# A counted loop over six middle batches, written out as straight code on every engine

### Which function is being tuned?

```python
# x (8, 1024, 256), adj (1024, 1024) of zeros and ones, 0.4 % of them ones
def L0(x, W, a, beta, mask):                       # graph attention
    h = einsum('bnc,cf->bnf', x, W)
    s1, s2 = h @ a[:F, 0], h @ a[F:, 0]
    e = leaky_relu(s1[:, :, None] + s2[:, None, :], 0.2) * mask
    att = softmax(e, axis=2)
    return elu(einsum('bij,bjf->bif', att, h) + beta * h)

def L1(x, adj, weight, bias):                      # graph convolution
    dis = where(deg > 0, rsqrt(deg), 0)            # deg = adj.sum(axis=1)
    norm_adj = adj * dis[:, None] * dis[None, :]
    return einsum('nm,bmo->bno', norm_adj, x @ weight) + bias

x = layernorm(x + L0(x, W0, a, beta, adj))
x = layernorm(x + L1(x, adj, W1, bias))
```

### What does the change do?

The counted loops are gone. `steps` runs through all 76 steps as straight code, and SyncE does the same with its rounds. The operations, their order on each engine, the buffers and the semaphores are as before; the counts waited for are now constants everywhere.

```diff
-            for g in range(-T // 2, T):
+            for g in range(-T // 2, (B + 1) * T):
                 step(g // T, g // T // 2, g // T % 2, g % T)
-            with eng.Fori(0, (B - 2) // 2) as i:
-                for b, half, u in ((i * 2 + 1, i, 1), (i * 2 + 2, i + 1, 0)):
-                    for t in range(T):
-                        step(b, half, u, t)
-            for b in (B - 1, B):
-                for t in range(T):
-                    step(b, b // 2, b % 2, t)
...
             for q in range(PAIRS):
                 load_x(1, 1, q)
-            with sp.Fori(0, (B - 4) // 2) as i:
-                round_(i * 2 + 1, i, 1)
-                round_(i * 2 + 2, i, 0)
-            for b in range(B - 3, B + 1):
+            for b in range(1, B + 1):
                 round_(b, (b - 1) // 2, b % 2)
```

### Where does the old version spend its time?

How to read it: one execution, slowest core, us unless ns; L and a number is a source line. 1 busy time by engine, 2 the same in 40 slices (tenths; PEclk the granted TensorE clock), 3 DMA queues, 4 the chain that set the end, 5 groups by cost and what they waited for, 6 DMA issues and landing times. The chain is left out here.

```text
span 559.0 us, 11432 instructions
## 1 busy us (share of the span) xinstructions
PE 490.9 (88%) x3416; PEld 448.8 (80%) x3416; DVE 467.0 (84%) x1138; ACT 415.4 (74%) x771; POOL 451.0 (81%) x752
## 2 busy tenths in 40 slices
PE   3377698999999999699999999699999999799974
PEld 3277676888989899598988899598988899688954
DVE  5989987989898988689899988789899988798726
ACT  2557677787987878488887878588887878797742
POOL 0158998897999889787989889797999889887963
PEclk9658899999999999799999999899999999999988
DMA  7921222010003101301014101301013001200102
GB/s 237 390 97 59 75 76 67 29 39 21 37 37 118 39 20 41 117 26 34 19 39 134 39 20 40 118 24 35 19 39 134 1 20 40 94 1 2 52 25 76
DMA packets 16919, 35.35 MB, mean 63 GB/s; under 512 B 2000, under 2 KB 2128, under 8 KB 16848
## 3 DMA queue, kind: packets, MB, share of 16 engines
q1 hardware_dynamic: 16848, 34.48, 17.6%
HBM read 26.08 MB, written 8.39 MB: 62 GB/s over the span
## 5 line engine op out<-in xcount | busy, mean ns | idle before, releaser
L742 PE MATMUL bank_att<-h_hi,pt_hi 128*128 128x256 f32 x512 | 149.5, 292 | 11.2 <-DVE pt_lo L684 11.2
L742 PE MATMUL bank_att<-h_hi,pt_lo 128*128 128x256 f32 x512 | 146.7, 286 | 0.0
L742 PE MATMUL bank_att<-h_lo,pt_hi 128*128 128x256 f32 x512 | 146.6, 286 | 0.0
L742 PEld LDWEIGHTS bank_att<-h_hi,pt_hi 128*128 128x128 f32 x512 | 99.0, 193 | 20.3 <-DVE pt_lo L684 10.1
L742 PEld LDWEIGHTS bank_att<-h_lo,pt_hi 128*128 128x128 f32 x512 | 99.2, 194 | 0.3
L742 PEld LDWEIGHTS bank_att<-h_hi,pt_lo 128*128 128x128 f32 x512 | 99.1, 194 | 0.0
L601 DVE SCALAR_TENSOR_TENSOR score<-score 128x1024 f32<-128x1024 f32 x64 | 85.4, 1334 | 3.2 <-ACT score L509 2.1
L770 PE MATMUL bank_acc<-adjT_hi,x1s_hi 128*128 128x512 f32 x256 | 79.5, 425 | 8.9 <-DVE gt_lo L568 5.5
L684 DVE TENSOR_TENSOR pt_lo<-bank_pt,pt_hi 128x512 fp32r<-128x512 f32 x128 | 82.0, 680 | 2.0 <-ACT pt_hi L494 2.0
L857 PE MATMUL bank_pt<-ident,prob 128*128 128x128 f32 x512 | 69.4, 280 | 15.8 <-DVE prob L592 11.2
L484 ACT ACTIVATE elu<-bank_att,per_row 128x256 f32<-128x256 f32 x64 | 30.4, 475 | 69.7 <-PE bank_att L742 59.4
(11 more groups left out here) (118 smaller groups left out, 1192.2 us busy)
## 6 DMA issues: line engine op xcount, KB each, us to landing
xT_sb<-xT_d SPq DMA_DIRECT2D x32, 256.0 KB, 2.6
x<-x_d SPq DMA_DIRECT2D x32, 256.0 KB, 3.7
out_d<-x SPq DMA_DIRECT2D x32, 256.0 KB, 2.0
adj_sb<-adj_d SPq DMA_DIRECT2D x8, 512.0 KB, 6.7
x<-adjT_d SPq DMA_DIRECT2D x8, 512.0 KB, 3.8
s2b<-W_d SPq DMA_DIRECT2D x1, 256.0 KB, 3.1
s2b<-a_d SPq DMA_DIRECT2D x1, 256.0 KB, 4.9
score<-W_d SPq DMA_DIRECT2D x1, 256.0 KB, 5.0
```

The costliest lines, as they stand in the source:

```text
L742: mm = pe.matmul(bank, lhs[l](p), rhs[r](p), start=first and j == 0, stop=last and j == len(passes) - 1, skip_group_check=skip)
```

### How fast was the old version?

| what | before |
|---|---|
| time, median of 3 runs (lowest to highest) | 560.44 us (560.34 to 563.06) |
| span of the profiled execution | 559.0 us |
| instructions in the profile | 11432 |
| PE busy / PEld busy | 490.9 us (88%) / 448.8 us (80%) |
| DVE busy | 467.0 us (84%) |
| POOL busy / ACT busy | 451.0 us (81%) / 415.4 us (74%) |
| DMA queues for instructions | q8: 35 packets, 0.57 MB; q14: 36 packets, 0.29 MB |
| HBM read and written | 26.08 MB and 8.39 MB, 62 GB/s over the span |

### What was predicted before the run?

The prediction took PE and DVE to share the limit in the middle batches, through the chain PE, ACT, DVE. Returns 11.0 us, exit 1 us and constant waits 1 us made 13 us off 560.4 us: 547.5 us, range 543 to 552 us.

### Did it help?

Run time went down by 2.4%.

| | before | straight code |
|---|---|---|
| time, median | 560.39 us | 547.58 us |
| span of the profiled execution | 559.0 us | 545.4 us |
| ratio, 95% interval | | 0.9764 (0.9728 to 0.98) |
| instructions in the profile | 11432 | 10466 |

The page of the straight kernel, its first lines, the slices and the DMA queues.

What follows compares the result with a forecast made beforehand.

Steps and rivals of the forecast that it cites:

- two returns of the loop: Heads of batches 3 and 5: first return 4.35 + 1.78 us, second 4.10 + 0.79 us, together 11.0 us saved.
- the exit: Leaving the loop after its last trip: estimated at 1 us saved, as the pipeline already drains there.
- waits with constants: Semaphore waits with constants instead of register arithmetic: may give about 1 us more over six batches.
- the stand at the return: DVE ahead of a batch's first operation: 2.88 us idle, read as engines refilling instruction streams after a return.
- all engines share the price: At the returns: all engines refill and stop, so the whole 11.0 us lies on the path that sets the end.
- what followed a return: Interval after each return: 1.78 and 0.79 us extra, with PE working for some us at the lower clock.
- The rival: Five boundaries between batches 1 and 6: straight code supplied late, 2.88 us each plus lower clock, about 567 us; slower by over 0.5%: 0.04.

### Why was the prediction right in its total and wrong in its terms?

The prediction had been 547.5 us, from three terms: two returns of the loop at 11.0 us, the exit at 1 us, and waits with constants at 1 us. Measured were 547.58 us, with a gain of 12.8 us in the medians and 13.6 us between the spans of the two profiled executions.

**The main cause.** The gain is VectorE's alone. With VectorE's loop put back by itself the kernel took 560.89 us; with the loops of TensorE, ScalarE and GpSimd put back and VectorE straight it took 547.53 us, and with the sync engine's loop alone 547.50 us. VectorE lost time in its loop in two ways. Behind each of the two returns to the top of the body it stood 2.88 and 2.69 us for its own instructions, the others then stood for VectorE, and the granted clock of TensorE fell to its lower level, 1.2 GHz, for some us. With all that, the steps behind the two returns were 4.64 and 3.46 us longer than in the straight kernel, 8.1 us of a sum of 14.1 us over all steps. And in each of the three trips through the loop body one of its instructions started 0.17 us late, which made steps 6 and 7 of the body's second batch 1.7 us longer: 5.2 us in all.

**Right: the stand at the return.** One row of VectorE with 2.88 us of idle time that no other engine ends, and full speed at the batch boundary inside the body, were read as a refill of the instruction streams. With one return instead of two there was one stand of 2.79 us; with that return moved to the middle of a batch the stand moved with it, 2.90 us. The Trainium skill, on the page "Runtime: NRT & Kernel Launch", section "Instruction fetch mechanics", says that instructions are fetched ahead in sequence only, and that a taken branch whose target lies outside the fetched window has to wait for a transfer. The trace agrees: there are four packets of instructions on one queue in the 7 us behind the first return, two of them within a microsecond of the moment at which VectorE ran dry, and none on that queue in the same stretch of the straight kernel.

**Wrong: that all engines share the price.** "All on the path that sets the end since every engine stops" was the argument. They did stop, but most of them for VectorE. ScalarE stood 1.96 us for instructions of its own, and yet a return of the three other compute engines cost 0.6 us when VectorE had none. In these runs a stand cost roughly what was left of it after the engine's waits at that place: a stand of VectorE of 2.90 us cost 1.64 us in the middle of a batch, where it waits 1.08 us for a product in any case, and one of 2.72 us cost 2.69 us at a batch's head.

**Wrong: the size of the return, 11.0 us.** It was taken as the excess of whole intervals between batches over one interval of the loop. Two of these intervals, 64.92 and 64.67 us, also held the slow steps 6 and 7 at the end of the body, 1.77 and 1.71 us over the straight kernel, which are no part of the return. The returns were 8.1 us. Two steps of arithmetic would have shown it: 64.92 minus 60.57 is 4.35 us, and the stand is 2.88 us; the 1.46 us that VectorE waited for GpSimd just ahead of the return stood in the same timeline and were left unexplained.

**Missed: the step that starts late, 5.2 us.** The two small terms, 1 us for the exit and 1 us for the register arithmetic, were both too large: the steps behind the exit cost 0.52 us, and all steps of the six batches apart from the slow pairs (steps 6 and 7 of batches 2, 4 and 6) and those behind the returns 0.3 us. But they filled most of the place of the third slow pair, 1.69 us, as the first two pairs were counted with the returns. That the total came out so close is luck: terms too large made up for one that was missing. The cause of the slow pairs is the place of one instruction in VectorE's stream. With 14 tiny instructions put ahead of everything else, and the loops and register counts untouched, the three pairs fell from 1.77, 1.71 and 1.69 us over the straight kernel to 0.11, 0.06 and -0.02 us, and the kernel took 554.84 us against 559.67 us, a ratio of 0.9895 (0.9861 to 0.9929). A transfer of instructions comes 0.7 us behind each late start, and with the 14 instructions put ahead it comes earlier in each trip, where VectorE waits for GpSimd in any case. The one idle time of VectorE for instructions in the straight kernel, 0.40 us ahead of 387.64 us, has such a transfer 0.7 us behind it as well. This fits a crossing into a new block of the stream; that the crossing itself makes the delay is argued from these transfers and not shown by itself.

**How 0.17 us become 1.7 us.** VectorE's late start makes GpSimd's chain of small operations 0.2 us late: the GpSimd operation beside the late one ends with it, 0.05 us behind it in either kernel. One of them then begins 0.01 us behind a VectorE operation of 1.22 us instead of 0.14 us ahead of it, and takes 1.77 us instead of 0.71 us; VectorE later waits for the end of that chain, 0.76 us. GpSimd is still late in the next step, where two earlier operations of its chain meet VectorE's long ones and take 1.41 and 1.29 us instead of 0.55 and 0.92 us. The Trainium skill, on the page "SBUF — State Buffer", section "SBUF: two separate sides", says that VectorE, in an operation with two SBUF inputs, and GpSimd take a pair of ports in turn, and that whichever comes second is held for the whole operation of the first. The trace agrees: the VectorE operation reads `score` and `adj_sb`, and in the straight kernel GpSimd's next operation, 0.19 to 0.20 us long where it runs alone, starts 0.64 us into it and ends with it, at 217.70 and 217.65 us. One side of the rule isn't seen: there the VectorE operation starts 0.14 us behind GpSimd's of 0.71 us and still lasts 1.22 us, its mean over all 64 tiles before.

**The clock's share.** The stretch of 14 us around the first return had a mean of 0.77 of the full clock, and the prediction counted what followed a return, 1.78 and 0.79 us, as its effect. In the run with the 14 instructions put ahead, one return passed at 1.00 throughout and cost 2.69 us. By that price the lower clock made up at most 1.95 us of the first return (4.64 us) and 0.8 us of the second (3.46 us), 2.7 us together; it is an estimate, as it takes the rest of the two returns to be equal.

**The rival** (straight code that can't be supplied in time, 567 us) didn't occur: each of the batches 1 to 5 took 60.38 to 60.39 us, and the only idle time of VectorE in them that nothing in the profile ends was 0.40 us, once.

### What carries over to other kernels?

Before a loop's cost is priced from the interval that holds its return, split that interval by step with an operation that every step has: what recurs at the same step of each trip need not belong to the return. Ask of each engine alone what its stand costs; here only the engine without spare time at the return had to be written out, and the other loops could have stayed. Where two engines' operations hold each other up, a change of 0.2 us in their order can cost ten times as much: here a change that only moved instructions took 0.9% off the time.

### What did the runs show of the hardware that was not expected?

- A return to the top of a loop body made VectorE stand 2.69 to 3.04 us for instructions in all eight returns measured, whether the DMA engines were 65% busy (in 228 to 231 us before) or 7% (return in mid-batch), and whether or not the other engines returned with it. ScalarE stood 1.33 to 1.96 us at the returns at a batch's head. GpSimd stood 2.12 us in the run with its return in mid-batch and not at all where VectorE had no return.
- The arithmetic on registers ahead of semaphore waits, in a loop body of 16 steps on four engines, was worth less than 0.1 us per batch of 60.4 us, on average.
- The same instruction of a loop body started 0.17 to 0.19 us late in every trip, and putting 14 instructions in front of the stream removed it.
- After the same kind of return the clock of TensorE fell in some cases and not in others: to 0.50 for 6 us behind the first return of the kernel before, where PE had stood 3.92 us, and not at all behind the second return of the run with the 14 instructions put ahead. In that run PE stood 2.46 us at the first return, where the clock fell, and 2.42 us at the second, where it didn't; what decided it stays open.
